# Another bank for the turned x1, another order on VectorE, and first gate units issued one stage earlier, in a token tower on one core

## What was changed

Four edits. The turned x1 goes to the two banks of `ps_v` in place of `bank[0]` and `bank[1]`, so the turn waits for the last step's `spun` in place of x2's copies; the first embedding product waits for x2's first copy in place of x1's. VectorE takes the maximum of x2 (`chunk_max`) behind the two `spun` products in place of ahead of them. It takes the reciprocal `ln_attn_inv` behind the first two scans in place of ahead of them. The three PSUM tensors of `gate_up` and `hidden` become the same ones, and the three gate units of chunk 0 are issued at the end of `gate_up`, the reduction of the factors between the first and the second, in place of at the start of `hidden`.

```diff
@@ -528,9 +528,9 @@
                     act.activation(dst[:, i, :], src[:, i, :], ACT.Identity, bias=ln.shift[:, i:i + 1],
                                    scale=ln.inv[:, i:i + 1]).then_inc(ln.out_done, 1)
 
-            def turned(x, h, dst, ready, done):
+            def turned(x, h, dst, src, ready, done):
                 act.wait_ge(ready, KH * x.c + h + 1)
-                act.activation(dst[:, h, :], bank[h][:, :], ACT.Copy).then_inc(done, 1)
+                act.activation(dst[:, h, :], src, ACT.Copy).then_inc(done, 1)
 
             def step(g, a, s, b, c, r, d, e):
                 if d:
@@ -563,11 +563,11 @@
                     wait(act, x2_stored[d.s2], 16 * d.half)
                     wait(act, max_done, d.c - 1)
                     for h in range(KH):
-                        turned(d, h, x2t[:, d.s2, :, :], x2_turned, x2t_done)
+                        turned(d, h, x2t[:, d.s2, :, :], bank[h][:, :], x2_turned, x2t_done)
                 if b:
                     wait(act, v_done, b.c)
                     for h in range(KH):
-                        turned(b, h, x1t, x1_turned, x1t_done)
+                        turned(b, h, x1t, ps_v[:, h * CH:(h + 1) * CH], x1_turned, x1t_done)
                 if s:
                     act.wait_ge(ln_emb.inv_done, s.c + 1)
                     act.wait_ge(centred_done, TPC * (s.c + 1))
@@ -612,23 +612,21 @@
                         turn(x2, d, h, x2_turned)
                 if b:
                     pe.wait_ge(ln_attn.out_done, TPC * (b.c + 1))
+                    wait(pe, spun_done, 2 * b.c)
                     for h in range(KH):
-                        if d:
-                            pe.wait_ge(x2t_done, KH * d.c + h + 1)
                         for i in range(TPC):
-                            mm = pe.matmul(bank[h][:, i * P:(i + 1) * P], h0[:, b.s4, i, h * P:(h + 1) * P],
+                            mm = pe.matmul(ps_v[:, h * CH + i * P:h * CH + (i + 1) * P], h0[:, b.s4, i, h * P:(h + 1) * P],
                                            diag[:, i, :], start=True, stop=True)
                         mm.then_inc(x1_turned, 1)
                 if g:
                     pe.wait_ge(rows_in[g.s2], 16 * 2 * (g.half + 1))
                     wait(pe, hid_done, g.c)
-                    if b:
-                        pe.wait_ge(x1t_done, KH * b.c + 1)
+                    if d:
+                        pe.wait_ge(x2t_done, KH * d.c + 1)
                     pe.matmul(bank[0][:, :], w.vrow[:, :], rows[:, g.s2, :], start=True, stop=True)\
                       .then_inc(pre_done, 1)
                 if b:
                     pe.wait_ge(x1t_done, KH * (b.c + 1))
-                    wait(pe, spun_done, 2 * b.c)
                     for o in range(KH):
                         for h in range(KH):
                             mm = pe.matmul(ps_v[:, o * CH:(o + 1) * CH], w.wv[:, h, o * P:(o + 1) * P], x1t[:, h, :],
@@ -680,16 +678,16 @@
                     wait(dve, centred_done, TPC * s.c)
                     for i in range(TPC):
                         summed(ln_emb, emb, ps_emb, gene[:, s.s2, :, :], i)
-                if e:
-                    dve.wait_ge(x2t_done, KH * (e.c + 1))
-                    dve.tensor_reduce(chunk_max[:, bass.ds(e.c, 1)], x2t[:, e.s2, :, :].rearrange("p h t -> p (h t)"), AX_X, ALU.max,
-                                      apply_absolute_value=True).then_inc(max_done, 1)
                 if c:
                     dve.wait_ge(v_done, c.c + 1)
                     wait(dve, scan_done, 4 * c.c)
                     for part, table in ((1, w.sin), (0, w.cos)):
                         dve.tensor_tensor(spun[:, part, :, :], ps_v[:, :].rearrange("p (h t) -> p h t", h=KH),
                                           table[:, :, CH * c.s2:CH * (c.s2 + 1)], ALU.mult).then_inc(spun_done, 1)
+                if e:
+                    dve.wait_ge(x2t_done, KH * (e.c + 1))
+                    dve.tensor_reduce(chunk_max[:, bass.ds(e.c, 1)], x2t[:, e.s2, :, :].rearrange("p h t -> p (h t)"), AX_X, ALU.max,
+                                      apply_absolute_value=True).then_inc(max_done, 1)
                 if d:
                     inverse(ln_ffn, d)
                 if d:
@@ -706,13 +704,13 @@
                 if e and not d:
                     dve.wait_ge(max_done, NC)
                     dve.tensor_reduce(w.largest[:, 0:1], chunk_max[:, :], AX_X, ALU.max).then_inc(largest_done, 1)
-                if b:
-                    inverse(ln_attn, b)
                 if c:
                     dve.wait_ge(spun_done, 2 * (c.c + 1))
                     wait(dve, im_done, c.c - 1)
                     for h in range(KH):
                         scan(c, 1, h)
+                if b:
+                    inverse(ln_attn, b)
                 if s:
                     dve.wait_ge(centred_done, TPC * (s.c + 1))
                     dve.wait_ge(ln_emb.inv_done, s.c + 1)
@@ -822,7 +820,7 @@
         up = sb("gu_up", [P, UNITS, UW])
         unit_max = sb("gu_unit_max", [P, 3, UNITS])
         chunk_max = sb("gu_chunk_max", [P, 3])
-        ps = [ctx.enter_context(nc.psum_tensor(f"gu_ps{i}", [P, UW], F32)) for i in range(UNITS)]
+        ps = w.unit_ps
         x_in = w.x_in
         up_stored = [sem(f"up_stored{u}") for u in range(UNITS)]
         int_done, hi_done, lo_done = sem("gu_int_done"), sem("gu_hi_done"), sem("gu_lo_done")
@@ -896,8 +894,12 @@
                         split_products(pe, ps[u], w.ffn[1], xhi, xlo, m.c, u).then_inc(mm_done, 1)
 
             run_steps(pe, step, OFFSETS, UNROLL, FIRST, LAST)
-            pe.wait_ge(largest_done, NC)
-            factors.reduce(pe)
+            for u in range(UNITS):
+                pe.wait_ge(up_out, UNITS * (NC - 1) + u + 1)
+                split_products(pe, ps[u], w.ffn[0], xhi, xlo, 0, u).then_inc(w.gate_mm_done, 1)
+                if u == 0:
+                    pe.wait_ge(largest_done, NC)
+                    factors.reduce(pe)
 
         @block.vector
         def _(dve):
@@ -983,11 +985,11 @@
         prod = sb("hd_prod", [P, UNITS, UW])
         unit_max = sb("hd_unit_max", [P, UNITS * NC])
         one_max = sb("hd_one_max", [P, 1])
-        ps = [ctx.enter_context(nc.psum_tensor(f"hd_ps{i}", [P, UW], F32)) for i in range(UNITS)]
+        ps = w.unit_ps
         ps_search = ctx.enter_context(nc.psum_tensor("ps_search", [P, UW], F32))
         up_in = w.up_in
         stored = [sem(f"prod_stored{u}") for u in range(UNITS)]
-        mm_done, gate_done, sig_done = sem("hd_mm_done"), sem("hd_gate_done"), sem("hd_sig_done")
+        mm_done, gate_done, sig_done = w.gate_mm_done, sem("hd_gate_done"), sem("hd_sig_done")
         sigq_done, gated_done, upq_done = sem("hd_sigq_done"), sem("hd_gated_done"), sem("hd_upq_done")
         prod_done, unit_done, largest_done = sem("hd_prod_done"), sem("hd_unit_done"), sem("hd_largest_done")
         pool_turn = sem("hd_pool_turn")
@@ -1040,8 +1042,6 @@
                         wait(pe, gate_done, UNITS * (m.c - 1) + u + 1)
                         split_products(pe, ps[u], w.ffn[0], xhi, xlo, m.c, u).then_inc(mm_done, 1)
 
-            for u in range(UNITS):
-                split_products(pe, ps[u], w.ffn[0], xhi, xlo, 0, u).then_inc(mm_done, 1)
             with search(pe):
                 run_steps(pe, attempt, *TRIES)
                 pe.wait_ge(tried_largest, UNITS * NC)
@@ -1290,10 +1290,13 @@
             w.cos, w.sin = sb(tables, "cos", [P, KH, T]), sb(tables, "sin", [P, KH, T])
             prepare(nc, io, w, dram)
             attend(nc, io, w, dram)
+        w.gate_mm_done = ctx.enter_context(nc.semaphore("gate_mm_done"))
         w.ints = sb(ctx, "x_parts", [P, 2, XHALF])
         xhi, xlo = (w.ints[:, part, :].bitcast(F16) for part in range(2))
-        gate_up(nc, w, dram, xhi, xlo)
-        hidden(nc, w, dram, xhi, xlo)
+        with ExitStack() as units:
+            w.unit_ps = [units.enter_context(nc.psum_tensor(f"unit_ps{i}", [P, UW], F32)) for i in range(UNITS)]
+            gate_up(nc, w, dram, xhi, xlo)
+            hidden(nc, w, dram, xhi, xlo)
         down(nc, w, dram, out)
 
 
```

## The program it belongs to

```python
h = _L0_tok_ref(x, expr, ...)            # gene_emb[ids] + expr_e + pos_emb, layer norm, gamma, beta
h = h + _L0_attn_ref(_layernorm(h), Wk, Wv, Wo, freqs)
h = h + _L0_ffn_ref(_layernorm(h), w_gate, w_up, w_down)

def _L0_attn_ref(x, Wk, Wv, Wo, freqs):
    v = (x @ Wv.T).astype(complex64)
    rotors = exp(1j * (t[:, None] * freqs[None, :]))
    memory_trace = cumsum(v * rotors, axis=1)
    return real(memory_trace * conj(rotors)) @ Wo.T

def _L0_ffn_ref(x, w_gate, w_up, w_down):
    x = act_qdq(x)                       # 16-bit, one scale from max |x| of the whole tensor
    up = act_qdq(x @ lpbq_dequant(w_up).T)
    gate = act_qdq(x @ lpbq_dequant(w_gate).T)
    gate = act_qdq(gate * fixed_qdq_u16(sigmoid(gate)))
    return act_qdq(gate * up) @ lpbq_dequant(w_down).T
```

## Where the time went without the edit

| what | before |
|---|---|
| median of 3 runs (range) | 1774.99 us (1773.97 to 1776.63) |
| the profiled execution: own time, span | 1775.38 us, 1773.5 us |
| busy over the span: PE, DVE, ACT, POOL | 85%, 79%, 58%, 30% |
| 150 to 300 us (inside `attend`), busy of 150 us: PE, DVE, ACT, POOL | 134.34, 139.64, 135.94, 120.60 us |
| first and last start of the 32 `back_re` (L734) | 125.6, 616.9 us |
| VectorE idle before L647 `ln_attn_inv`, released by ScalarE's root L522, 150 to 590 us | 21.7 us in 28 waits |

### One profiled run, no edit

One profiled execution on the slowest core, in us unless ns is written; L12 is line 12 of the kernel. 1 busy time (PEld: TensorE's weight loads), 2 busy tenths in 40 slices (PEclk: granted clock), 3 DMA queues, 4 the chain that ended last, 5 costly groups with the idle time before them and its releaser, 6 DMA issues. The chain is left out here.

```text
span 1773.5 us, 26457 instructions
## 1 busy us (share of the span) xinstructions
PE 1500.8 (85%) x8182; PEld 900.1 (51%) x8182; DVE 1395.9 (79%) x2115; ACT 1028.4 (58%) x1910; POOL 532.4 (30%) x338
## 2 busy tenths in 40 slices
PE   0368888888888669999999999898787783999998
PEld 0246666666666434444444444333333331888887
DVE  8658999999999847777777777689999999454454
ACT  2368998989999632222222222289999996333332
POOL 4157888878888400000000000023322321000000
PEclk9989999999999879999999999999999997999999
DMA  3012222322223223333333333368888843468986
GB/s 123 14 38 86 99 102 103 108 97 93 103 105 107 88 85 128 135 133 142 142 136 125 131 133 137 132 239 302 301 301 300 305 158 115 147 221 305 330 309 243
DMA packets 100569, 283.87 MB, mean 160 GB/s; under 512 B 18335, under 2 KB 36262, under 8 KB 100390
## 3 DMA queue, kind: packets, MB, share of 16 engines
q1 hardware_dynamic: 77478, 249.69, 38.9%
q0 software_dynamic: 6144, 16.79, 3.2%
q10 hardware_dynamic: 16896, 16.78, 2.7%
HBM read 143.90 MB, written 139.30 MB: 160 GB/s over the span
## 5 line engine op out<-in xcount | busy, mean ns | idle before, releaser
L1099 POOL TENSOR_SCALAR hd_sigq<-hd_sig 128x1024 uint16<-128x1024 f32 x96 | 100.5, 1047 | 768.1 <-ACT hd_sig L1072 547.9
L874 ACT ACTIVATE gu_up<-gu_ps 128x1024 f32<-128x1024 f32 x96 | 98.3, 1024 | 371.3 <-PE gu_ps L804 371.3
L802 PE MATMUL gu_ps<-x_parts,ffn 128*128 (+1 forms) x768 | 291.9, 380 | 4.4 <-DVE x_parts L923 4.4
L803 PE MATMUL gu_ps<-x_parts,ffn 128*128 (+1 forms) x768 | 291.8, 380 | 0.0
L804 PE MATMUL gu_ps<-x_parts,ffn 128*128 (+1 forms) x768 | 291.8, 380 | 0.0
L1238 PE MATMUL dn_ps<-ffn,dn_hi 128*128 128x256 f16 x768 | 210.4, 274 | 14.6 <-DVE dn_lo L1253 14.4
L1239 PE MATMUL dn_ps<-ffn,dn_hi 128*128 128x256 f16 x768 | 210.1, 274 | 0.0
L1240 PE MATMUL dn_ps<-ffn,dn_lo 128*128 128x256 f16 x768 | 210.1, 274 | 0.0
L802 PE MATMUL hd_ps<-x_parts,ffn 128*128 (+1 forms) x384 | 147.6, 384 | 62.3 <-ACT hd_gate L1068 58.6
L1216 ACT ACTIVATE dn_int<-x_parts,factor 128x3072 int16<-128x3072 f32 x32 | 91.3, 2855 | 179.6 <-DVE dn_res L1258 86.9
L507 POOL DMA_INDIRECT gene<-in_gene_emb,ids x128 | 151.6, 1185 | 37.0 <-issue 30.6
(11 more groups left out here) (181 smaller groups left out, 3302.0 us busy)
## 6 DMA issues: line engine op xcount, KB each, us to landing
up_scratch<-gu_up SPq DMA_DIRECT2D x96, 512.0 KB, 2.6
prod_scratch<-hd_prod SPq DMA_DIRECT2D x72, 512.0 KB, 2.9
x_parts<-prod_scratch SPq DMA_DIRECT2D x24, 1536.0 KB, 9.1
bridge<-up_scratch SPq DMA_DIRECT2D x64, 512.0 KB, 4.0
h_scratch<-h SPq DMA_DIRECT2D x32, 512.0 KB, 2.6
x2t_scratch<-x2t SPq DMA_DIRECT2D x32, 512.0 KB, 2.6
bridge<-x2t_scratch SPq DMA_DIRECT2D x32, 512.0 KB, 4.0
hd_up_last<-up_scratch SPq DMA_DIRECT2D x32, 512.0 KB, 4.1
```

What stands on the lines that cost most here:

```text
L802: pe.matmul(ps[:, i * CH:(i + 1) * CH], wa, hi, start=(h == 0), stop=False)
L803: pe.matmul(ps[:, i * CH:(i + 1) * CH], wa, lo, start=False, stop=False)
```

## Timing with the edit

The edit hardly moved the run time (-0.38%).

The changed kernel takes 1770.21 us, median of 7 runs (1764.46 to 1772.6), against 1774.99 us for the kernel before in the same runs (1773.97 to 1778.27). The ratio is 0.9962, 95% interval 0.9946 to 0.9977: faster by 4 to 10 us. That lies inside the forecast's range, 1766 to 1787 us, but the forecast was no change. Its profiled execution spans 1767.8 us, 5.7 us less than that of before.

A forecast was written before the change was run, and what follows sets the result against it. The prediction took `attend`'s loop `spun`, reciprocal, diagonals, x1, v to absorb the gain: 0 to +3 us over 31 steps, about +1 in the last, -3 from `hidden`'s earlier start, sum about +1 us, 1776 us; range 1766 to 1787.

The forecast's parts named there:

- its term for `attend`: In `attend`: 0 to +3 us over 31 steps, and about +1 us in the last steps.
- VectorE's wait for ScalarE's root goes, but VectorE waits for v instead: In `attend`: the 0.91 us wait before `ln_attn_inv` goes; without the maximum before `spun`, VectorE only waits for v.
- The loop `spun`, reciprocal, diagonals, x1, v, `spun` takes the gain away: In `attend`: `spun` to reciprocal grows from 5.92 to about 7.9 us, so the gain is lost in this loop.
- The sum for a step of `attend`, 0 to +0.1 us: Diagonals 0.4 us later, x1 about 0.4 back: the step stays at 15.85 us or lengthens by up to 0.1.
- The first and last steps, +1 us: In `attend`: about +1 us in the last steps, where nothing hides a later reciprocal.
- The passage into `hidden`, 3 us: Between `gate_up` and `hidden`: `hd_gate` can begin at about 1153.7 in place of 1156.83, carried through as -3 us.
- The sum of the terms, +1 us: Whole kernel: `attend` steps, last steps and the start of `hidden` sum to about +1 us, 1776 us, no change.
- its two other ways, 1789 and 1765 us: In `attend`: each step 0.5 us longer, 1789 us; or more slack in v's loop, 0.3 us a step won, 1765 us.
- The term of the sum that counted on this: In `attend`: `spun` to reciprocal loses about 0.55 us for which `ln_ffn_shift` stretches while GpSimd adds beta.

## Looking back

### Why the prediction was wrong, though its mechanism was largely right

The forecast was 1776 us, no change, with `attend` 1 to 4 us slower and the passage from `gate_up` to `hidden` 3 us faster. The kernel became faster, by a ratio of 0.9962 (0.9946 to 0.9977), to 1770.21 us from 1774.99 us. **The main cause of the measured gain is the earlier start of `hidden`:** the first gate unit's result is taken over 8.8 us after the last up unit in place of 12.5 us, and with this edit alone the ratio was 0.9981 (0.9971 to 0.9991), 3.4 us. The rest came from `attend`: its three edits alone gave 0.9984 (0.9973 to 0.9995), 2.8 us. The two intervals overlap; that the start of `hidden` is the larger part rests on the profiles, where it is 3.7 us. **The step of the prediction that failed is its term for `attend`**, 1 to 4 us slower, where the runs show it 2.8 us faster. That the three edits of `attend` gave no more is because one of them, the maximum behind `spun`, lengthens the loop that bounds the step: with it alone undone the kernel took 1742.93 us, 31 us less than the kernel before.

- **VectorE's wait for ScalarE's root goes, but VectorE waits for v instead.** Right. Between 180 and 560 us the wait before `ln_attn_inv` fell from 18.5 us to nothing, and one for v before `spun` rose from 0.4 to 34.3 us.
- **The loop `spun`, reciprocal, diagonals, x1, v, `spun` takes the gain away.** Right. With the change it bounds the step at 15.83 us, and the step before was 15.89 us. Made 0.50 us longer, by x1's turn waiting for x2's copies again, the step became 16.33 us and the time 1786.75 us. Made shorter, by the maximum taken out of it, the step became 14.97 us.
- **What held the step at 15.89 us before.** The prediction named no loop for it; it said only that GpSimd waits for the scans. That is a loop as well, here in the kernel before:

```profile
428.53 3.32 POOL L490 TENSOR_TENSOR back_im<-memory,sin 128x1024 f32<-128x1024 f32 x1 [1.92 <-DVE memory L657]
...
432.07 2.36 POOL L495 TENSOR_TENSOR read<-back_re,back_im 128x1024 f32<-128x1024 f32 x1 [0.22 <-POOL back_im L490]
...
434.38 2.37 POOL L499 TENSOR_TENSOR h<-h,beta 128x1024 f32<-128x1024 f32 x1
...
436.86 0.51 ACT L518 ACTIVATE squares<-h,ln_attn_mean 128x256 bf16<-128x256 f32 x1 [0.46 <-POOL h L499]
...
438.96 0.30 ACT L522 ACTIVATE ln_attn_sd<-ln_attn_square,eps 128x4 f32<-128x4 f32 x1
...
439.38 0.18 DVE L647 RECIPROCAL ln_attn_inv<-ln_attn_sd 128x4 f32<-128x4 f32 x1 [0.91 <-ACT ln_attn_sd L522]
...
444.46 3.40 POOL L490 TENSOR_TENSOR back_im<-memory,sin 128x1024 f32<-128x1024 f32 x1 [1.76 <-DVE memory L657]
```

  GpSimd's `back_im`, `read` and the sum with beta, ScalarE's squares and root, VectorE's reciprocal and its four scans (`memory`) release one another in turn, and from one `back_im` to the next it is 15.93 us. With the reciprocal put back ahead of the scans the step was 15.88 us wherever the maximum stood. So the kernel before was held by this loop at 15.9 us, the changed one by the loop through v at 15.8 us, and moving the reciprocal and the maximum at once exchanged one for the other.
- **The sum for a step of `attend`, 0 to +0.1 us.** Part of the term that failed. The way from `spun` to the reciprocal was put at 7.9 us and measured 7.66 us: the two scans took 2.22 us, not 2.31, and `ln_ffn_shift` gave back 0.63 us, not 0.55 (from the start of `ln_ffn_inv` to the first `centred` it is 0.32 us, before 0.95). So the diagonals start 7.91 us after `spun`, before 7.67 us: +0.24 us and not +0.4. x1's turn then starts 1.41 us behind them, before 1.79 us: -0.38 us, as forecast. The mean step fell by 0.065 us, 1.6 us over 25 steps, where 0 to +3 us had been forecast for 31.
- **The first and last steps, +1 us.** The prediction counted this for the last steps and left the first ones at nothing without a reason. From step 0 to step 4 the two profiles with the old order and bank (the kernel before, and the one with the early gate units alone) have 62.6 and 61.4 us, the two with the new ones (the changed kernel, and the one with the edits of `attend` alone) 59.9 and 60.8 us: 1.7 us less on average. For the last steps, up to the factor of x, they have 63.8 and 64.3 us against 65.0 and 64.0 us: 0.5 us more on average, less than the profiles differ among themselves. With the 1.6 us of the even steps this makes the 2.8 us, but single profiles differ by 1 us here, so how much of the 1.7 us is the order stays open. The granted clock has a part in the spread. From 148 to 150 us it was 0.50, the lower level of 1.2 GHz, in the kernel before and 1.00 (2.4 GHz) in the changed one, and the output products needed 5.15 and 3.72 us:

```profile
147.59 5.15 PE L594 MATMUL ps_out<-wo,read 128*128 128x256 f32 x16 [2.65 <-POOL read L495]
```

```profile
146.49 3.72 PE L594 MATMUL ps_out<-wo,read 128*128 128x256 f32 x16 [0.71 <-POOL read L495]
```

  TensorE had been idle for 2.65 us ahead of the slow ones and 0.71 us ahead of the fast ones; but one step earlier in the kernel before it had been idle for 2.83 us, and the same products took 3.72 us. Each of the four profiles with the reciprocal ahead of the scans has one such slow group of output products in its first steps, 5.15 to 5.41 us, and none of the four with it behind them has. At the other end, between 575 and 590 us, it is the changed kernel whose granted clock is the lower, 0.67 against 0.89: TensorE had been idle for 3.00 us ahead of 579.72, and the eight v products from 586.26 took 5.77 us against 3.70 us elsewhere.
- **The passage into `hidden`, 3 us.** Right, and a little low: 3.7 us in the profiles. The prediction's reason was the order of the work alone. TensorE makes the three units while the factors are worked out, and so it also stays at the higher clock: the twelve products of the first unit take 2.6 us in place of 5.1 us. `hidden` keeps its length, 343.0 us to the first `dn_int`, so the whole of it reaches the end.
- **The sum of the terms, +1 us.** It does not follow from them: 0 to +3, +1 and -3 us give -2 to +1 us, 1773 to 1776 us, and the forecast took the upper end. The prices of its two other ways, 1789 and 1765 us, both lie outside its range of 1766 to 1787 us.

The 0.82 us of the small `ln_ffn_shift` before the change are a wait for GpSimd:

```profile
435.94 0.82 DVE L651 SCALAR_TENSOR_TENSOR ln_ffn_shift<-ln_ffn_total,ln_ffn_inv 128x4 f32<-128x4 f32 x1
```

It starts at 435.94 and ends at 436.76, and GpSimd's addition of beta, 2.37 us from 434.38, ends at 436.75. In the changed kernel that addition ends at 432.95, the shift starts at 433.64, and takes 0.16 us. The Trainium skill, page "SBUF — State Buffer", section "SBUF: two separate sides", says that VectorE with two SBUF inputs and a GpSimd operation that reads SBUF take one port pair in turns, each for a whole instruction. The trace agrees: the shift has two SBUF inputs and ends with the addition, to 0.01 us. The term of the sum that counted on this had the right sign.

The Trainium skill, page "Perfetto Trace Analysis", section "Optimization Strategies", advises to work on those engines that block the critical path while TensorE waits. How long TensorE waits in all does not say which work that is here: its wait for GpSimd's `read` between 180 and 560 us fell from 25.6 to 16.8 us with the change, and rose to 37.7 us with the maximum and the reciprocal both put back, while the time of that kernel, 1769.06 us, stayed that of the changed one.

### What to carry to other kernels

In a pipelined loop over several engines, list the engines' own sums of work, and write down each closed loop of waits with its length before moving an instruction: here the step was as long as the longest of them, and an edit that shortens one may put its work into the next (here 15.9 and 15.8 us, while with both shortened it was 14.97 us). An instruction whose result nobody needs soon, like the maximum here, did best where its engine waits anyway, ahead of the wait; behind it, it lengthened the loop that made the wait. Work issued across the border between two stages can be worth more than its own length: here it also kept TensorE from standing idle, and with it the granted clock. And where edits of one change pull against each other, undo them one at a time: a gain of 0.4% hid one of 1.8%.

### What the runs showed of the hardware

The same small VectorE operation, 128x4 elements with two SBUF inputs, took 0.16 us alone and 0.82 us beside a GpSimd addition over 128x1024 elements. Eight f32 products of 512 columns took 3.70 us at a granted clock of 1.00, and 5.77 us from 586.26 us on, where the granted clock was 0.64 on average. f16 products of 512 columns, issued back to back, started 0.43 us apart at a granted clock of 0.50 and 0.22 us apart at 1.00. The stretch from the first `dn_int` to the end, the same in all kernels, took 272.0 to 278.2 us from one profile to the next; differences of 0.2% in one profile are within that.
